# Router transfers moved up in the queue, and the splits of image 1's rows moved from VectorE to GpSimd, in the experts of a vision tower kernel

## The diff under test

The router's five small transfers are issued after the spreads of blocks 3 and 4 instead of after those of blocks 3 to 10. The splits of image 1's chunks run on GpSimd instead of VectorE; VectorE's reciprocal, which they read, now signals a semaphore. The turns at which rows are transposed go from 4, 10, ..., 46 to 11, 16, ..., 46 (routes one turn later each), and a split comes four turns ahead of them instead of two. VectorE prepares the router at turn 9 instead of 3. The ranking comes one turn later (51 to 66), and the table is turned at turn 70 instead of 67.

```diff
--- before.py
+++ after.py
@@ -1903,7 +1903,7 @@
                         sum_down()
 
 
-RANK_AT = (50, 53, 56, 59, 62, 65)
+RANK_AT = (51, 54, 57, 60, 63, 66)
 
 
 def routing(nc, d, X3, squares, ident, fT, weight, expert_weights):
@@ -1934,7 +1934,7 @@
     return out
 
 
-ROWS_AT, ROWS_APART = 4, 6
+ROWS_AT, ROWS_APART, SPLIT_AHEAD = 11, 5, 4
 
 
 def expert_turns(last):
@@ -1943,7 +1943,7 @@
     for n in range(CHUNKS, BATCH * CHUNKS):
         turns[ROWS_AT + ROWS_APART * (n - CHUNKS)].append(("rows", n))
         turns[ROWS_AT + ROWS_APART * (n - CHUNKS) + 1].append(("route", n))
-    turns[RANK_AT[-1] + 2].append(("weights", 1))
+    turns[RANK_AT[-1] + SPLIT_AHEAD].append(("weights", 1))
     return turns
 
 
@@ -2053,6 +2053,8 @@
         out_made = m.sem("out_made")
         stored = m.sem("stored")
         dve_chain = m.sem("dve_chain")
+        pool_chain = m.sem("pool_chain")
+        inverse_made = m.sem("inverse_made")
         block = ctx.enter_context(nc.Block())
 
         def wait_taken(eng, i):
@@ -2094,12 +2096,14 @@
                     sp.dma_start(wb[k][first:end, :],
                                  wd[e, j * 2 * CH:(j + 1) * 2 * CH].partition_broadcast(end - first)).then_inc(wb_in[k], 16)
 
-            for k in range(WB_HELD - 1, HM):
-                spread(0, k)
+            spread(0, WB_HELD - 1)
+            spread(0, WB_HELD)
             for top_half in (0, C):
                 sp.dma_start(ln2[top_half:top_half + C, :], d["ln2_w"]).then_inc(router_in, 16)
                 sp.dma_start(rraw[top_half:top_half + C, :], d["router"]).then_inc(router_in, 16)
             sp.dma_start(limit[:], d["limit"]).then_inc(router_in, 16)
+            for k in range(WB_HELD + 1, HM):
+                spread(0, k)
             for j in range(1, N // 2):
                 if j == N // 4:
                     sp.wait_ge(wd_stored, 16 * NE)
@@ -2270,11 +2274,33 @@
 
         @block.gpsimd
         def _(pool):
+            chain = Chain(pool, pool_chain)
+
+            def split(n):
+                tiles = slice(n * CT, (n + 1) * CT)
+                own = pair[:, n % PAIR_SLOTS, :, :]
+                if n >= CHUNKS + PAIR_SLOTS:
+                    wait_ready(pool, ("rows", n - PAIR_SLOTS))
+                if n > CHUNKS:
+                    pool.wait_ge(pair_made, n - CHUNKS)
+                if n == CHUNKS:
+                    pool.wait_ge(inverse_made, 1)
+                chain.then(pool.tensor_tensor(flat[:], X3[:, tiles, :], bcast(weight[:, tiles, 0], 2, C),
+                                             ALU.mult))
+                chain.ready()
+                chain.then(pool.tensor_copy(own[:, :, 0:C].bitcast(F32R), flat[:]))
+                chain.ready()
+                pool.tensor_tensor(own[:, :, C:2 * C], flat[:], own[:, :, 0:C],
+                                  ALU.subtract).then_inc(pair_made, 1)
+
             for g in range(ALL):
                 n, k = place(g)
                 if k == 0:
                     tiles = slice(n * CT, (n + 1) * CT)
                     pool.tensor_tensor(H[:, tiles, :], H[:, tiles, :], X3[:, tiles, :], ALU.add).then_inc(x3_added, 1)
+                chunk, apart = divmod(g - ROWS_AT + SPLIT_AHEAD, ROWS_APART)
+                if 0 <= chunk < CHUNKS and not apart:
+                    split(CHUNKS + chunk)
                 if g % HM in BY_DVE:
                     continue
                 rows = blocks[k][0]
@@ -2288,21 +2314,6 @@
         def _(dve):
             chain = Chain(dve, dve_chain)
 
-            def split(n):
-                tiles = slice(n * CT, (n + 1) * CT)
-                own = pair[:, n % PAIR_SLOTS, :, :]
-                if n >= CHUNKS + PAIR_SLOTS:
-                    wait_ready(dve, ("rows", n - PAIR_SLOTS))
-                if n > CHUNKS:
-                    dve.wait_ge(pair_made, n - CHUNKS)
-                chain.then(dve.tensor_tensor(flat[:], X3[:, tiles, :], bcast(weight[:, tiles, 0], 2, C),
-                                             ALU.mult))
-                chain.ready()
-                chain.then(dve.tensor_copy(own[:, :, 0:C].bitcast(F32R), flat[:]))
-                chain.ready()
-                dve.tensor_tensor(own[:, :, C:2 * C], flat[:], own[:, :, 0:C],
-                                  ALU.subtract).then_inc(pair_made, 1)
-
             def margin():
                 wait_taken(dve, TURN["route", N - 1])
                 chain.then(dve.tensor_tensor(logits[:], both[:, :, 0, :], both[:, :, 1, :], ALU.add))
@@ -2360,8 +2371,7 @@
             image = slice(BT, 2 * BT)
             dve.tensor_scalar(mean_square[:], squares[:, image], 1.0 / C, RMS_EPS, ALU.mult, ALU.add).then_inc(mean_made, 1)
             dve.wait_ge(root_made, 1)
-            chain.then(dve.reciprocal(weight[:, image, 0], mean_square[:]))
-            chain.ready()
+            dve.reciprocal(weight[:, image, 0], mean_square[:]).then_inc(inverse_made, 1)
 
             def router():
                 dve.wait_ge(router_in, 80)
@@ -2413,11 +2423,8 @@
                 for i in range(2):
                     if g >= 2 * HM + LAG + 2 + 2 * i and (g - LAG - 3 - 2 * i) % (2 * HM) == 2 * HM - 1:
                         finish((g - LAG - 3 - 2 * i) // (2 * HM) * 2 + i)
-                if g == 3:
+                if g == ROWS_AT - SPLIT_AHEAD + 2:
                     router()
-                chunk, apart = divmod(g - ROWS_AT + 2, ROWS_APART)
-                if 0 <= chunk < CHUNKS and not apart:
-                    split(CHUNKS + chunk)
                 if g == RANK_AT[0]:
                     margin()
                 elif g == RANK_AT[1]:
```

## The computation

```python
flat = _rmsnorm(x, ln2_w).reshape(-1, Cx)              # 8192 rows x 64
probs = softmax(flat @ router_w.T)                     # 8 experts
tp, ti = top_k(probs, 2);  tp = tp / (sum(tp) + 1e-09)
weights = sum(tp[..., None] * one_hot(ti, 8), axis=1)
for e in range(8):
    hh = silu(flat @ w1[e].T) * (flat @ w3[e].T)       # 170 hidden channels
    out = out + weights[:, e:e + 1] * (hh @ w2[e].T)
return x + out
```

## The kernel as it stood

| | before |
|---|---|
| time, median of 3 runs | 2228.62 us (2228.34 to 2231.75) |
| the profiled execution | 2234.79 us, span 2233.0 us |
| TensorE (PE) busy | 2037.6 us, 91% |
| VectorE (DVE) busy | 1553.1 us, 70% |
| ScalarE (ACT) busy | 1393.8 us, 62% |
| GpSimd (POOL) busy | 519.2 us, 23% |
| experts stage | about 1911 us to the end |

### Its profile

One profiled execution on the slowest core, in us unless ns is written; L12 is line 12 of the kernel. 1 busy time (PEld: TensorE's weight loads), 2 busy tenths in 40 slices (PEclk: granted clock), 3 DMA queues, 4 the chain that ended last, 5 costly groups with the idle time before them and its releaser, 6 DMA issues. The chain is left out here.

```text
span 2233.0 us, 29669 instructions
## 1 busy us (share of the span) xinstructions
PE 2037.6 (91%) x10612; PEld 1162.7 (52%) x10612; DVE 1553.1 (70%) x2025; ACT 1393.8 (62%) x2140; POOL 519.2 (23%) x621
## 2 busy tenths in 40 slices
PE   6799999999999995789989999999999998688998
PEld 2578888778888884333333323323223232454655
DVE  5687777767777774788778878765776652457665
ACT  5577777677777773345566666776777776233443
POOL 3551211200000003322334010012011011355776
PEclk9799999999999996799999999999999998699999
DMA  3000000000000001000000000000000000554674
GB/s 88 0 1 1 1 1 1 1 1 1 1 1 1 1 1 27 23 12 12 15 19 8 12 15 1 8 1 8 6 6 21 27 25 25 138 129 115 165 171 96
DMA packets 41012, 66.06 MB, mean 30 GB/s; under 512 B 17539, under 2 KB 28323, under 8 KB 40867
## 3 DMA queue, kind: packets, MB, share of 16 engines
q1 hardware_dynamic: 40147, 64.03, 11.9%
q10 hardware_dynamic: 720, 0.13, 0.0%
HBM read 52.04 MB, written 2.36 MB: 24 GB/s over the span
## 5 line engine op out<-in xcount | busy, mean ns | idle before, releaser
L1724 DVE TENSOR_REDUCE ca.peaks<-ca.pM 128x2 f32<-128x1024 f32 (+3 forms) x576 | 627.5, 1132 | 256.3 <-PE ca.pM L1364 131.8
L1594 ACT ACTIVATE ca.probs<-ca.pS 128x512 f32<-128x512 f32 (+3 forms) x1152 | 590.0, 559 | 261.4 <-PE ca.pS L1383 219.0
L1383 PE MATMUL ca.pS<-ca.QT,ca.KT 99*128 99x512 bf16 (+3 forms) x1152 | 421.1, 372 | 36.9 <-ACT ca.probs L1594 31.9
L1364 PE MATMUL ca.pM<-ca.KT,ca.QT 96*128 96x512 bf16 (+3 forms) x1152 | 381.3, 371 | 35.9 <-DVE ca.peaks L1724 27.4
L691 ACT ACTIVATE ga.attn<-ga.pS 128x1024 f32<-128x1024 f32 x256 | 262.9, 1027 | 185.5 <-PE ga.pS L591 140.2
L814 DVE TENSOR_TENSOR ga.attn_lo<-ga.attn,ga.attn_hi 128x1024 fp32r<-128x1024 f32 x256 | 321.7, 1257 | 26.0 <-DVE ga.attn_hi L808 1.4
L1405 PE MATMUL ca.pO<-ca.probs,ca.VA 128*32 128x512 f32 (+3 forms) x2304 | 291.1, 578 | 0.1
L1383 PEld LDWEIGHTS ca.pS<-ca.QT,ca.KT 99*128 99x128 bf16 x1152 | 110.0, 98 | 336.9 <-ACT ca.probs L1594 302.7
L693 ACT ACTIVATE ga.attn<-ga.attn 128x1024 f32<-128x1024 f32 x256 | 271.6, 1061 | 8.1
L808 DVE CAST ga.attn_hi<-ga.attn 128x1024 fp32r<-128x1024 f32 x256 | 189.1, 739 | 78.2 <-ACT ga.attn L693 74.3
L2284 POOL TENSOR_TENSOR ex.hidden<-ex.part,ex.act 128x512 f32<-128x512 f32 (+1 forms) x128 | 180.4, 1425 | 123.0 <-DVE ex.part L2384 97.9
(11 more groups left out here) (296 smaller groups left out, 2599.3 us busy)
## 6 DMA issues: line engine op xcount, KB each, us to landing
ex.wb_rest<-routed SPq DMA_DIRECT2D x32, 320.0 KB, 10.7
ex.wb_rest<-routed SPq DMA_DIRECT2D x16, 512.0 KB, 9.5
ex.wb<-routed SPq DMA_DIRECT2D x16, 320.0 KB
tok.x<-x SPq DMA_DIRECT2D x16, 256.0 KB, 9.1
ex.wb<-routed SPq DMA_DIRECT2D x8, 512.0 KB, 4.9
ex.wb<-routed SPq DMA_DIRECT2D x8, 448.0 KB
ex.wb_rest<-routed SPq DMA_DIRECT2D x8, 448.0 KB
ca.QT<-ca.QP SPq DMA_DIRECT2D x32, 96.0 KB, 2.4
```

Source lines behind the costliest of these rows:

```text
L1364: last = pe.matmul(pM[:, h, 0:keys], QT[0:STACK, n % 3, h, t * P:(t + 1) * P], KT[0:STACK, b, h // 2, c * CH:c * CH + keys], start=True, s ...
L1383: last = pe.matmul(pS[:, h % 2, q0:CH], KT[:, b, h // 2, (c * CT + t) * P:(c * CT + t + 1) * P], QT[:, n % 3, h, q0:CH], start=True, stop= ...
L1594: act.activation(probs[:, e % 2, hh, q0:CH], pS[:, hh % 2, q0:CH], ACT.Exp, scale=float(HD) ** -0.5).then_inc(probs_made, 1)
L1724: dve.tensor_reduce(peaks[:, t, 2 * k:2 * k + 2, c:c + 1].rearrange("p h c -> p (h c)"), pM[:, 2 * k:2 * k + 2, 0:keys], AX.X, ALU.max).th ...
```

## Forecast, written ahead of the run

TensorE should pace the first 88 of 176 blocks but often waits. Gains of 16.5 + 11 + 2 = 29.5 us, less 1 for spreads and 6 for GpSimd stalls, net 22.5 us: 2206 us, range 2196 to 2216.

## Measured

Faster: a run takes 1.5% less time than it did.

| | before | after |
|---|---|---|
| time, median | 2228.48 us (2228.14 to 2231.75, 4 runs) | 2195.70 us (2194.65 to 2196.89, 4 runs) |
| ratio of after to before | | 0.985, 95% interval 0.9833 to 0.9867 |
| span of the profiled execution | 2233.0 us | 2193.7 us |
| TensorE / VectorE / GpSimd busy | 2037.6 / 1553.1 / 519.2 us | 2022.4 / 1541.3 / 533.9 us |

The change makes the kernel 32.8 us (1.5%) faster, 0.3 us beyond the low end of the forecast range. The two spans differ by more, 39.3 us: the profiled execution of before was itself 6.3 us above the kernel's median, and its experts stage began 3.5 us later. So the medians are read for how much, the traces for where waits stood; lengths within the stage, counted from its first projection, leave out what came ahead of it.

A forecast was written before the change was run, and what follows sets the result against it.

The forecast's parts named there:

- The router's stop: First half of the experts stage: TensorE's 13.5 us wait for VectorE's router and 3 us of slow clock go, 16.5 us.
- The pushed-back spreads: Remaining spreads, starting about 3 us later in the experts stage, land just in time, with 1 us of waits.
- Waits on pair and turned: TensorE's 9.5 us on pair mostly go by earlier splits, 2.9 us on turned by a later table; 11 us counted.
- GpSimd pays: Blocks 11 to 46: GpSimd, 56 us of work against about 60 us of TensorE, causes 6 us of new stalls.
- The slow clock: TensorE, first 88 blocks: 3 us lost behind the router's stop and about 2 us behind the other stops go.
- The strongest rival: GpSimd's rounding copy and broadcast multiply cost 5 us per split more, 40 us come back: 2246 us; slower given 0.04.

## Review

### Why the prediction was wrong in size

The direction and most of the mechanism held; the forecast was 22.5 us faster, 2206 us (2196 to 2216), and 32.8 were measured. The main cause of the gain is that TensorE no longer stops in the first half of the experts: 13.5 us on the router, 9.5 us on the split rows, 2.9 us on the turned routing table, and the lower clock that followed such stops (0.53 of full speed behind the first). The ladder of kernels has each median set against its own runs of the kernel before, and beside it how long each one's trace took from the first projection to turn 86; what follows took 143.3 to 143.4 us in every trace:

| kernel | faster than before by | first 86 turns |
|---|---|---|
| before | | 179.8 us |
| router's transfers moved up, nothing else | 14.0 us | 162.6 us |
| + new turns of transposes, routes and ranking, splits two turns ahead on VectorE as before | 24.3 us | 154.4 us |
| + splits four turns ahead, still on VectorE | 29.0 us | 147.9 us |
| + splits on GpSimd (the change), and once more | 32.8 and 33.2 us | 144.0 and 144.0 us |
| the change with the router's transfers last | 22.7 us | 154.7 us |
| the change with the multiply and cast of each split done twice | 28.2 us | 147.8 us |

Neighbouring steps of 4 to 5 us have medians whose intervals touch or overlap (2200.74 us is 0.9857 to 0.9892 of before, the change 0.9831 to 0.9861 once more); the traces agree with their sign and roughly with their size. The one trace of before is of an execution 6.3 us above its median, so its first step in the last column may be some 3 us too large.

- **The router's stop, 13.5 us of idle TensorE and 3 us of slow clock, would go (16.5 us).** Right in mechanism and about right in size. Moving the transfers alone gained 14.0 us by the medians and 17.2 in the traces, with 1.3 us of the stop left, since VectorE prepared the router at turn 3 there; moving them back in the changed kernel cost about 10 us. The last of the transfers, 4 KB, was issued 4.3 instead of 11.2 us behind the first projection and landed in 2.5 instead of 10.6 us.
- **The pushed-back spreads would cost 1 us.** The trace shows no cost: no wait of VectorE is put down to them. The forecast held that all of them had landed long before the stop ended. That reading was wrong: the one issued last landed at 1930.3 us, 1.4 us before VectorE went on. In the kernel after, the one issued last landed 22.0 us behind the first projection, and its block's turn came 30 us behind it.
- **Waits on pair and turned, with 2 us of slow clock, would give 13 us.** Right in sum: the new turns and the longer lead together gave 15 us (29.0 - 14.0). But this was credited to the lead, and the lead alone was the smaller part, 5 to 6.5 us: with the old lead of two turns on the new schedule the waits on pair came to 5.2 us, where the old turns had 11.5. The 2.9 us on the turned table went, and TensorE's one wait on ScalarE's silu grew from 1.4 to 2.8 us. It stands where ScalarE loads activation tables for 1.28 us each on both sides of the ranking's exponential, and waits 0.84 us in between for VectorE to make its input.
- **The failed step: "GpSimd pays", 6 us of new stalls.** It paid next to nothing, and moving the splits from VectorE to GpSimd gained about 4 us. This one term, +6 forecast against about -4 measured, is as large as the whole 10 us by which the forecast fell short; the others, 1.5 us too much for the router with its spreads and 2 us too little for the waits on pair and turned, nearly cancel. Two things were wrong in it. First, the load was priced nearly right (1.90 us a split instead of 2.25), but not what it does: with GpSimd 81% to 89% busy in the first two laps, TensorE waited 0.4 us on it. Repeating two of a split's three instructions, 9.3 us of extra work, made these laps only 2.2 us longer. The likely reason is that finished hidden blocks stand in a ring ahead of TensorE; no run changed the ring. Second, VectorE got no credit for what it was relieved of. With the splits on it, four turns ahead, the first two laps were 1.4 and 0.6 us longer, and TensorE had a wait of 1.6 us on part in them that the change does not have. That is about half of the 4 us. Another 1.6 us lay in the third lap's clock (0.96 against 1.00), and that is not shown to belong to the move: behind the same 2.8 us stop the clock was 1.00 in both traces of the change, 0.61 with the splits on VectorE, but also 0.57 with the splits on GpSimd and the router's transfers last. Why it fell there and not in the change stays open.
- **The slow clock, 3 us behind the router's stop and 2 us behind the others,** was priced too small for the trace: TensorE's busy time for nearly the same work fell by 12.2 us over the first 64 turns. Moving the router's transfers alone took 6.6 us off it over 86 turns. Part of the 12.2 may belong to the profiled execution, 6.3 us slower than the median.
- **The strongest rival, GpSimd's cast and broadcast multiply at several times an add,** was far off: 484 and 678 ns, below the 746 ns of an add.

### What to carry to other kernels

A small transfer that gates an engine goes ahead of bulk transfers in the same queue; here that was worth 10 to 14 us for five transfers of 8 KB together. When work moves from one engine to another, price both sides: here the receiver took most of the load in its slack, and the relief of the donor counted because TensorE waited for it. Short stops of TensorE cost more than their length when the clock falls behind them, so add up TensorE's busy time for equal work beside the waits. When runs differ by a few us, compare the changed stretch alone: its start varied by 8.5 us between traces, and two traces of one kernel agreed on its length within 0.1 us.

### What the runs showed of the hardware

VectorE's short SBUF instructions took several times longer beside GpSimd. With the splits on VectorE, its cast of 128x256 took 0.29 us at the least and 1.26 us in the median of eight; one of the long ones and the GpSimd instruction that it ran beside:

```profile
1979.09 1.35 POOL L2288 TENSOR_TENSOR ex.hidden<-ex.part,ex.act 80x512 f32<-80x512 f32 x1 [2.46 <-ACT ex.act L2251]
...
1979.33 1.27 DVE L2307 CAST ex.pair<-ex.flat 128x256 fp32r<-128x256 f32 x1
```

The cast ends at 1980.60 us, just behind the product's end at 1980.44. Six of the eight casts started while a GpSimd product was under way; each took 1.26 or 1.27 us and ended 0.14 to 0.16 us behind that product. The other two ran while GpSimd was idle and took 0.29 us. The Trainium skill (SBUF — State Buffer, Who interferes with whom) describes this as a port pair that the two engines share, held for a whole instruction while the other is blocked; the ends of these six casts agree. In the changed kernel the same cast on GpSimd took 0.40 us in the median, and the router's three tiny instructions on VectorE, 0.23, 0.17 and 0.17 us before, took 0.67, 1.19 and 1.19 us, without making TensorE wait.
